# Linear attention: VectorE and ScalarE share the weighing by segments instead of by banks, and three steps change their place

## The chip, the cores and the metric

The kernel runs on one core of a Trainium2 chip. The metric is the device time of one execution in microseconds (us). An execution is one launch of a whole two-layer model block; the stage that the change touches is one of seven and runs from about 50 to 185 us of the span.

## The reference, cut to what matters

The stage is the linear attention of layer 0, on x of shape (8, 256, 128): 8 sequences ("batches" here), 256 tokens, 16 heads of 8. Tokens fall into N = 8 segments of 32. The kernel works on a batch at a time.

```
pq = elu(q) + 1;  pk = elu(k) + 1                       # per head
S_chunk = einsum('bnchk,bnchv->bnhkv', pkc, vc)
S_cum = cumsum(S_chunk, axis=1)                         # boundary_states
inter + intra = causal linear attention, divided by denom = <pq, z> + EPS
x_out = x + attn_out @ Wo.T
sc_cached = (u . m_stack) * scale, masked to past segments;  sc_cur = (u . m_current) * scale
attn_w = softmax([sc_cached, sc_cur])                   # N + 1 gates per token
h_retrieved = einsum('btn,bthk,bnhkv->bthv', gates_cached, pq, boundary_states)
out = gate_current * x_out + h_retrieved
```

The change is about h_retrieved: for every past segment n, pq times the state of n is a row of 128 values for each token, and this row is multiplied ("weighed") by the token's gate for n. A token of the second half of the sequence (tokens 128 to 255, partitions 0 to 127 of `h = 1`) has up to 7 past segments, one of the first half has 3: 7 + 3 = 10 products of 128 values for each partition.

## The kernel before, in words

All instruction streams are written out by hand, one for each engine, with semaphores between them; no planner orders anything. A stage has one function per engine (`lin_tensor`, `lin_scalar`, `lin_gpsimd`, `lin_vector`), each with a `batch(b, ...)` that is unrolled eight times. While batch b is finished, batch b+1 is prepared by the same streams, so the order in `batch` is the order of the work.

**TensorE (PE)**, per batch: `denominators` (L644), `retrieve` (L700: 8 matmuls, into banks 3 to 6; bank 3+g holds 32 of the 128 value columns, for each of the 10 segment slots), `project_out(b-1)` (L708), `turn_y(b+1)` (L591), `scores(b,1)` (L670), `project_in(b+1)` (L603 to L608, writes banks 4 and 5, which hold what was retrieved, and so waits for `ret_used` to reach 2(b+1)), `cumulative_means` (L596), `scores(b,2)`, `values(b,0)` (L682), `turn_means` (L615), `retrieval_scores` (L620), `carried` (L690), `scores(b,3)`, `turn_phi` (L629), `key_sums` (L636), `end_states` (L657), `values(b,1)`, `scores(b+1,0)`. Each `scores(b,k)` fills banks 0 and 1, which VectorE's `mask(b,k)` (L980) must have read before the next `scores`.

**ScalarE (ACT)**, per batch: `invert` (L835 copies the denominators out of bank 2, L837 takes the logarithm, L839 the exponential of its negative), `weigh` (L827: ten ACTIVATEs of 128x64, banks 5 and 6), then `prepare(b+1)`, which starts with `copy_y` (L771, bank 2 to `l_yT`, the input of `project_in`), and goes on with `copy_v` (L786), `add_one` (L795), `copy_means` (L775), `exp_phi` (L800), `copy_g` (L780), `copy_phi` (L805 to L808), `exp_gates` (L815).

**VectorE (DVE)**, per batch: `normalise_batch` (L318), `divide(b-1)` (L1031), `mask(b,0)`, `weigh` (L1002: two TENSOR_TENSORs, 448 and 192 columns, banks 3 and 4), `add_output(b-1)` (L1038, waits for `out_psum`, that is L708), `token_stats` (L278), `mask(b,1)`, `segment_means` (L927, L928), `least_qk` (L936), `mask(b,2)`, `current_scores` (L951, and the COPY L956), `phi` (L943, whose result `turn_phi` waits for), `mask(b,3)`, `gate_scores` (L962, L966), `add_retrieved` (L1012, L1017), `keep_states` (L988, L991), `normalise_gates` (L972, L973), `products` (L1024, input of `denominators`).

**GpSimd (POOL)**, per batch: `sum_retrieved` (L881 to L886, adds up the weighed rows, starts when `ret_used` is 2b+2), `correct_inverse` (L893 to L896), `segment_values(b+1)` (L870, two instructions, whose result `end_states` waits for).

The semaphores that matter: `ret_psum` (retrieve is done), `ret_used` (counts the engines that have finished weighing, two per batch), `gates_done`, `out_psum`, `rec` (the links of the inverse), `yT`, `g`, `pqk`, `a` (masks done).

Of the kernel before, what the change touches and what calls it, by code (L numbers as in the profile page):

```python
# [19 lines left out]
ACT = mybir.ActivationFunctionType  # L20
# [96 lines left out]
def build(nc, x_in, w_in, c_in, out):  # L117
    ctx = ExitStack()
    with ctx:
# [426 lines left out]
        KEPT = NST * SEG  # L546
        ret_banks = banks[:, 3 * 512:(3 + GROUPED) * 512].rearrange("p (g c) -> p g c", g=GROUPED)

        def retrieved(h, groups):

            n = NST if h else FIRST - 1
            at = 0 if h else KEPT
            return ret_banks[:, groups, at:at + n * SEG].rearrange("p g (n v) -> p g n v", n=n)

        def weighed(h, groups):

            n, at = (NST, 0) if h else (FIRST - 1, NST)
            return l_ret[:, at:at + n, groups.start * SEG:groups.stop * SEG].rearrange("p n (g v) -> p g n v", v=SEG)

        def values_of(parity, h):  # L560
            return l_v[parity][:, h * LH * VSTEP:(h + 1) * LH * VSTEP].rearrange("p (k c) -> p k c", c=VSTEP)[:, :, 0:LK]
# [6 lines left out]
        def lin_tensor(pe, S, prev, behind):  # L568
# [154 lines left out]
            def batch(b, parity, first, last):  # L723

                denominators(b)
                retrieve(b, parity)
                if not first:
                    project_out(b - 1)
                if not last:
                    turn_y(b + 1, 1 - parity)  # L730
                scores(b, 1, parity)

                if not last:
                    project_in(b + 1)
                    cumulative_means(b + 1, 1 - parity)
                scores(b, 2, parity)
                values(b, 0, parity)

                if not last:
                    turn_means(b + 1)  # L740
                    retrieval_scores(b + 1)
                carried(b, parity)
                scores(b, 3, parity)

                if not last:
                    turn_phi(b + 1)
                    key_sums(b + 1)
                    end_states(b + 1)
                values(b, 1, parity)
                if not last:  # L750
                    scores(b + 1, 0, 1 - parity)
# [14 lines left out]
        def lin_scalar(act, S, prev):  # L766
            norm_scalar(act, S, 1)

            def copy_y(b):
                act.wait_ge(S["yT_psum"], b + 1)  # L770
                act.activation(l_yT[:], y_to, ACT.Copy).then_inc(S["yT"], 1)  # L771

            def copy_means(b):
                act.wait_ge(S["tails"], b + 1)
                act.activation(l_mcur[:], mean_to.rearrange("p (h d) -> p h d", h=HALVES),  # L775
                               ACT.Copy).then_inc(S["mcur"], 1)

            def copy_g(b):
                act.wait_ge(S["g_psum"], b + 1)
                act.activation(l_g[:], mean_to[:, 0:NSEG], ACT.Copy).then_inc(S["g"], 1)  # L780

            def copy_v(b, parity):

                act.wait_ge(S["proj"], b + 1)
                for h in range(HALVES):
                    ins = act.activation(values_of(parity, h),  # L786
                                         bank[5][:, h * 256:h * 256 + D].rearrange("p (k v) -> p k v", v=LK), ACT.Copy,
                                         scale=scale2[:, bass.ds((b - S["first"]) * HALVES + h, 1)])
                ins.then_inc(S["v"], 1)

            def add_one(b):

                act.wait_ge(S["qk_min"], b + 1)
                for h in range(HALVES):
                    act.activation(l_q1[:, h, :], bank[4][:, h * 256:(h + 1) * 256], ACT.Identity,  # L795
                                         bias=c("ones")[:, 0:1],
                                         scale=scale2[:, bass.ds((b - S["first"]) * HALVES + h, 1)])

            def exp_phi(b):
                act.activation(l_e[:], l_e[:], ACT.Exp).then_inc(S["exp"], 1)  # L800

            def copy_phi(b, parity):

                act.wait_ge(S["pT_psum"], b + 1)
                act.activation(l_pqT[parity][:], bank[6][:, 0:T], ACT.Copy)  # L805
                act.activation(l_pkT[parity][:], bank[6][:, T:2 * T], ACT.Copy)
                for n in range(COPIES):
                    ins = act.activation(l_pqm[parity][:, n, :], bank[6][:, 0:T], ACT.Copy, scale=c("strips")[:, n:n + 1])  # L808
                ins.then_inc(S["masked"], 1)

            def exp_gates(b, parity):

                act.wait_ge(S["mx"], b + 1)
                for h in range(HALVES):
                    ins = act.activation(l_gates[parity][:, h, :], l_sc[:, h, :], ACT.Exp, bias=l_mx[:, h:h + 1],  # L815
                                         accum_out=l_sum[:, h:h + 1])
                ins.then_inc(S["gates"], 1)

            def weigh(b, parity):

                act.wait_ge(S["gates_done"], b + 1)
                act.wait_ge(S["ret_psum"], b + 1)
                wait(act, S["ret_sum"], 4 * b)
                groups = slice(GROUPED // 2, GROUPED)
                for h, count in ((1, NST), (0, FIRST - 1)):
                    for n in range(count):
                        ins = act.activation(weighed(h, groups)[:, :, n, :], retrieved(h, groups)[:, :, n, :], ACT.Copy,  # L827
                                             scale=l_gates[parity][:, h, n:n + 1])
                ins.then_inc(S["ret_used"], 1)

            def invert(b):

                act.wait_ge(S["den_psum"], b + 1)
                wait(act, S["rec"], INVERT * b)
                act.activation(l_den[:], den_to, ACT.Identity, bias=c("eps")).then_inc(S["rec"], 1)  # L835
                act.wait_ge(S["rec"], INVERT * b + 1)
                act.activation(l_ln[:], l_den[:], ACT.Ln).then_inc(S["rec"], 1)  # L837
                act.wait_ge(S["rec"], INVERT * b + 2)
                act.activation(l_raw[:], l_ln[:], ACT.Exp, scale=-1.0).then_inc(S["rec"], 1)  # L839

            def prepare(b, parity):
                copy_y(b)
                copy_v(b, parity)
                add_one(b)
                copy_means(b)
                exp_phi(b)
                copy_g(b)
                copy_phi(b, parity)
                exp_gates(b, parity)

            act.wait_ge(filled, 2)
            prepare(S["first"], 0)

            def batch(b, parity, first, last):
                invert(b)
                weigh(b, parity)
                if not last:
                    prepare(b + 1, 1 - parity)

            every_batch(S, batch)  # L860
# [49 lines left out]
        def lin_vector(dve, S, prev):  # L910
# [84 lines left out]
            def weigh(b, parity):  # L995

                dve.wait_ge(S["gates_done"], b + 1)
                dve.wait_ge(S["ret_psum"], b + 1)
                wait(dve, S["ret_sum"], 4 * b)
                groups = slice(0, GROUPED // 2)  # L1000
                for h, count in ((1, NST), (0, FIRST - 1)):
                    ins = dve.tensor_tensor(weighed(h, groups), retrieved(h, groups),  # L1002
                                            l_gates[parity][:, h, 0:count].unsqueeze(1).unsqueeze(3)
                                            .to_broadcast([P, GROUPED // 2, count, SEG]), ALU.mult)
                ins.then_inc(S["ret_used"], 1)

            def add_retrieved(b, parity):

# [44 lines left out]
            def batch(b, parity, first, last):  # L1053
                if not last:
                    normalise_batch(b + 1, 1 - parity)
                if not first:
                    divide(b - 1)
                mask(b, 0)
                weigh(b, parity)
                if not first:  # L1060
                    add_output(b - 1, 1 - parity)
                    token_stats(dve, S, b - 1)
                mask(b, 1)
                if not last:
                    segment_means(b + 1)
                    least_qk(b + 1)
                mask(b, 2)
                if not last:
                    current_scores(b + 1)
                    phi(b + 1)  # L1070
                mask(b, 3)
                if not last:
                    gate_scores(b + 1)
                add_retrieved(b, parity)
                if not last:
                    keep_states(b + 1)
                    normalise_gates(b + 1, 1 - parity)
                    products(b + 1, 1 - parity)
# [1979 lines left out]
```

## Time and profile before

| | |
|---|---|
| median of 3 runs | 821.91 us (814.12 to 823.18) |
| profiled execution | 819.83 us, span 818.0 us |
| mean granted TensorE clock | 0.972 |
| PE | 759.5 us busy, 93% of the span |
| DVE | 567.6 us, 69% |
| ACT | 405.2 us, 50% |
| POOL | 178.7 us, 22% |
| chain that ended last | PE 79%, DVE 8%, ACT 8%, issue 3%, DMA 1% |

All times in this document are microseconds from the start of the span unless ns is said. "PE" is TensorE's matmuls, "PEld" its weight loads. "Idle before" is the time in which an engine stood still before an instruction, and behind the arrow stands what released it. Instructions are pipelined on an engine, so one can start a little before the one ahead of it has ended; the start-to-start distance is then less than the duration. "issue" is time in which nothing that the profile shows was waited for. In the shares of busy time, PE leads everywhere, but this is a mean over seven stages.

### The profile page before, as it was taken

What the parts mean: (1) busy time and instruction counts of PE and PEld (TensorE: products, weight loads), DVE (VectorE), ACT (ScalarE), POOL (GpSimd) and SP (SyncE); (2) the same over time, 40 slices, a digit from 0 to 9 for tenths busy, and PEclk for the clock granted to TensorE, in tenths of its full rate; (3) what the DMA queues carried; (4) which work ended last, traced back from release to release, by engine and by line L of the source; (5) the groups of instructions that cost most, each with busy time, mean ns of one, the idle gap of its engine ahead of it and who ended that gap; (6) DMA issues with size and microseconds to landing.
All of it is one profiled execution on the core that took longest, in us unless ns stands there. A gap on an engine that the chain in (4) does not pass through costs nothing.

```text
span 818.0 us, 22683 instructions
## 1 busy us (share of the span) xinstructions
PE 759.5 (93%) x8982; PEld 534.8 (65%) x8982; DVE 567.6 (69%) x1624; ACT 405.2 (50%) x1036; POOL 178.7 (22%) x376
## 2 busy tenths in 40 slices
PE   4879899889889999998999799999989999998996
PEld 3845565547767777777777355555557777777785
DVE  4556788874756777776666778878766777776663
ACT  2535555543444544443454277777744444443442
POOL 6003553440100000001256066441200000000000
PEclk9987999988999999999999699999999999999998
DMA  6000000000000000000015213332000000000000
GB/s 240 1 1 1 1 2 2 2 2 1 0 2 2 2 2 2 2 2 2 2 26 154 54 41 100 108 93 57 3 2 2 3 2 2 2 3 2 14 14 27
DMA packets 13768, 20.12 MB, mean 25 GB/s; under 512 B 1504, under 2 KB 12128, under 8 KB 12256
## 3 DMA queue, kind: packets, MB, share of 16 engines
q1 hardware_dynamic: 13520, 18.48, 7.9%
q8 instruction: 72, 1.18, 0.6%
q14 instruction: 32, 0.26, 0.1%
q10 hardware_dynamic: 144, 0.20, 0.1%
HBM read 14.35 MB, written 4.19 MB: 23 GB/s over the span
## 4 chain that ended last, share of the span: by engine, by line
PE 79%; DVE 8%; ACT 8%; issue 3%; DMA 1%; DVEq 0%; SPq 0%; ACTq 0%
PE bank L1971 7%; PE bank L1891 7%; PE bank L1957 6%; PE bank L1211 4%; PE bank L1254 4%; PE bank L1934 4%; PE bank L1898 4%; PE bank L1997 4%; PE bank L1239 3%; PE bank L670 3%; PE bank L2203 2%; PE bank L337 2%; PE bank L2155 2%; PE bank L2142 2%; PE bank L2150 2%
## 5 line engine op out<-in xcount | busy, mean ns | idle before, releaser
L1623 DVE TENSOR_REDUCE arena<-bank 128x2 f32<-128x512 f32 x128 | 86.1, 689 | 22.4 <-PE bank L1211 20.5
L1395 ACT ACTIVATE arena<-bank 128x512 f32<-128x512 f32 x128 | 75.4, 598 | 36.0 <-PE bank L1239 35.4
L2581 DVE TENSOR_REDUCE arena<-bank 128x4 f32<-128x768 f32 x64 | 61.2, 957 | 29.2 <-PE bank L1934 25.4
L2326 ACT ACTIVATE arena<-bank 128x768 f32<-128x768 f32 x64 | 51.9, 811 | 29.7 <-PE bank L1963 29.7
L2498 POOL TENSOR_TENSOR arena<-arena,c_sb 128x8 bf16<-128x8 f32 x32 | 7.3, 227 | 270.4 <-issue 234.6
L1891 PE MATMUL bank<-arena,w_sb 128*128 128x256 f32 x256 | 62.6, 384 | 0.7 <-ACT arena L2283 0.7
L1957 PEld LDWEIGHTS bank<-arena 64*64 64x64 f32 x1024 | 35.1, 132 | 32.2 <-issue 30.7
L1957 PE MATMUL bank<-arena 64*64 64x192 f32 (+1 forms) x1024 | 54.8, 309 | 0.7 <-ACT arena L2326 0.7
L1211 PE MATMUL bank<-arena 72*128 72x256 bf16 x256 | 52.0, 287 | 3.6 <-DVE arena L1623 3.6
L2289 ACT ACTIVATE arena<-bank 128x512 f32<-128x512 f32 x32 | 19.1, 597 | 72.2 <-PE bank L1891 72.2
L1891 PEld LDWEIGHTS bank<-arena,w_sb 128*128 128x128 f32 x256 | 45.5, 190 | 8.7 <-issue 2.5
L1239 PE MATMUL bank<-arena 128*128 128x256 bf16 x256 | 49.9, 277 | 0.3 <-ACT arena L1395 0.2
L2573 DVE TENSOR_SCALAR arena<-bank 128x512 f32<-128x512 f32 x32 | 22.1, 691 | 38.8 <-PE bank L1891 38.3
L980 DVE TENSOR_TENSOR arena<-bank,c_sb 128x1024 f32<-128x1024 f32 x32 | 39.0, 1219 | 14.2 <-PE bank L670 14.2
L1934 PE MATMUL bank<-arena 64*64 64x192 f32 (+1 forms) x1024 | 46.7, 297 | 2.0 <-DVE arena L2581 1.5
L2621 DVE SCALAR_TENSOR_TENSOR arena<-arena,c_sb 16x256 f32<-16x256 f32 x98 | 46.2, 471 | 2.5
L1971 PE MATMUL bank<-arena 128*32 128x192 f32 x1024 | 47.5, 326 | 0.0
L1254 PE MATMUL bank<-arena 128*32 128x256 f32 x512 | 40.7, 391 | 0.0
L670 PE MATMUL bank<-arena 32*128 32x512 f32 x128 | 39.0, 687 | 1.8 <-DVE arena L980 1.5
L1963 PE MATMUL bank<-arena,c_sb 64*64 64x128 bf16 (+1 forms) x512 | 40.1, 228 | 0.0
L1997 PE MATMUL bank<-w_sb,arena 128*128 128x128 f32 x256 | 35.3, 281 | 4.2 <-DVE arena L2637 4.1
L1971 PEld LDWEIGHTS bank<-arena 128*32 128x32 f32 x1024 | 33.2, 110 | 8.5
(309 smaller groups left out, 1759.9 us busy)
## 6 DMA issues: line engine op xcount, KB each, us to landing
arena<-q_dram SPq DMA_DIRECT2D x24, 192.0 KB
arena<-k_dram SPq DMA_DIRECT2D x24, 192.0 KB
w_sb<-w_dram SPq DMA_DIRECT2D x2, 1538.5 KB, 10.9
q_dram<-arena SPq DMA_DIRECT2D x24, 64.0 KB, 2.8
k_dram<-arena SPq DMA_DIRECT2D x24, 64.0 KB, 2.0
x<-x_dram SPq DMA_DIRECT2D x4, 256.0 KB, 4.6
out_dram<-x SPq DMA_DIRECT2D x4, 256.0 KB, 2.3
arena<-arena SPq DMA_DIRECT2D x32, 4.0 KB
```

What stands on the lines that cost most here:

```text
L670: ins = pe.matmul(bank[n][:, :], l_pkT[parity][rows, h * P:(h + 1) * P], l_pqm[parity][rows, :, h * P:(h + 1) * P], start=True, stop=True)
L1211: ins = pe.matmul(bank[s % 2][:, h * T:(h + 1) * T], a_stack[n % 3][0][0:STACK_ROWS, u, h * P:(h + 1) * P], a_stack[n % 3][1][0:STACK_ROWS ...
L1239: ins = pe.matmul(bank[2 + u % 2][:, k * T:(k + 1) * T], a_stack[b % 3][1][:, u, k * P:(k + 1) * P], a_stack[b % 3][0][:, u, :], start=Tru ...
L1254: ins = pe.matmul(bank[4 + n][j * VCOLS:(j + 1) * VCOLS, 0:T], a_v[b % VDEEP][:, at:at + VCOLS], a_pT[:, u % (2 * GROUP), k, :], start=s + ...
L1395: act.activation(a_pT[:, u % (2 * GROUP), :, :].rearrange("p k t -> p (k t)"), bank[2 + u % 2][:, :], ACT.Exp).then_inc(S["p"], 1)
L1623: dve.tensor_reduce(a_mx[:, i % 2, :, u % GROUP], bank[s % 2][:, :].rearrange("p (h k) -> p h k", h=HALVES), AX_X, ALU.max, negate=True).t ...
L1891: ins = pe.matmul(to[:, j * T:(j + 1) * T], w_sb[:, at:at + P], S["light_memory"].zT[b % 2][:], start=True, stop=True)
L1934: ins = pe.matmul(bank[j][cells, at:at + hi - lo], q[rows, pair, wd * WIN:(wd + 1) * WIN], k[rows, pair, lo:hi], start=True, stop=True, sk ...
L1957: pe.matmul(bank[2 + j][cells, at:at + hi - lo], k[rows, pair, wd * WIN:(wd + 1) * WIN], q[rows, pair, lo:hi], start=True, stop=False, ski ...
L1971: ins = pe.matmul(to[u * E_COLS:(u + 1) * E_COLS, h * WIN:h * WIN + KEYS], stationary(h, u), S["light_memory"].p[:, 2 * s + u // 2, u % 2, ...
L1997: ins = pe.matmul(bank[7][:, T + h * D:T + (h + 1) * D], turned[:, k % 2, h * P:(h + 1) * P], w_sb[:, at:at + D], start=k == 0, stop=k == ...
L2581: dve.tensor_reduce(S["light_memory"].mx[:, s, :, :, i].rearrange("p h j -> p j h"), two_banks(0)[:, :, 0:SPAN].rearrange("p j (h k) -> p ...
```

## The change

Four edits, all in the linear attention.

1. The weighing is split by segment slots. VectorE takes slots 0 to 3 (of the second half's seven) in one TENSOR_TENSOR of 512 columns over all four banks; ScalarE takes slots 4 to 9 in six ACTIVATEs of 128 columns, each over all four banks. Since both now read all four banks, VectorE waits until ScalarE has finished (`ret_used` at 2b+1).
2. ScalarE: `copy_y(b+1)` leaves `prepare`, and `invert` is cut in two. The order is now: copy of the denominators, `weigh`, `copy_y(b+1)`, logarithm and exponential, rest of `prepare`. The first batch's `copy_y` stands ahead of its `prepare`, as before.
3. VectorE: `add_output(b-1)` and `token_stats` stand ahead of `weigh`.
4. PE: `carried(b)` stands ahead of `retrieval_scores(b+1)`.

```diff
@@ TensorE, batch
                 if not last:
                     turn_means(b + 1)
+                carried(b, parity)
+                if not last:
                     retrieval_scores(b + 1)
-                carried(b, parity)
                 scores(b, 3, parity)
@@ ScalarE, weigh
-                groups = slice(GROUPED // 2, GROUPED)
-                for h, count in ((1, NST), (0, FIRST - 1)):
-                    for n in range(count):
-                        ins = act.activation(weighed(h, groups)[:, :, n, :], retrieved(h, groups)[:, :, n, :], ACT.Copy,
-                                             scale=l_gates[parity][:, h, n:n + 1])
+                for n in range(BY_VECTOR, NST + FIRST - 1):
+                    h, segment = (1, n) if n < NST else (0, n - NST)
+                    ins = act.activation(weighed(n), retrieved(n), ACT.Copy, scale=l_gates[parity][:, h, segment:segment + 1])
                 ins.then_inc(S["ret_used"], 1)
@@ ScalarE, batch (invert now ends behind L835, invert_rest is L837 and L839)
                 invert(b)
                 weigh(b, parity)
+                if not last:
+                    copy_y(b + 1)
+                invert_rest(b)
                 if not last:
                     prepare(b + 1, 1 - parity)
@@ VectorE, weigh
-                groups = slice(0, GROUPED // 2)
-                for h, count in ((1, NST), (0, FIRST - 1)):
-                    ins = dve.tensor_tensor(weighed(h, groups), retrieved(h, groups),
-                                            l_gates[parity][:, h, 0:count].unsqueeze(1).unsqueeze(3)
-                                            .to_broadcast([P, GROUPED // 2, count, SEG]), ALU.mult)
-                ins.then_inc(S["ret_used"], 1)
+                dve.wait_ge(S["ret_used"], 2 * b + 1)
+                dve.tensor_tensor(l_ret[:, 0:BY_VECTOR, :].rearrange("p n (g v) -> p g n v", v=SEG),
+                                  ret_banks[:, :, 0:BY_VECTOR * SEG].rearrange("p g (n v) -> p g n v", v=SEG),
+                                  l_gates[parity][:, 1, 0:BY_VECTOR].unsqueeze(1).unsqueeze(3)
+                                  .to_broadcast([P, GROUPED, BY_VECTOR, SEG]), ALU.mult).then_inc(S["ret_used"], 1)
@@ VectorE, batch
                 mask(b, 0)
-                weigh(b, parity)
                 if not first:
                     add_output(b - 1, 1 - parity)
                     token_stats(dve, S, b - 1)
+                weigh(b, parity)
                 mask(b, 1)
```

with `BY_VECTOR = 4`, `retrieved(n) = ret_banks[:, :, n*SEG:(n+1)*SEG]` and `weighed(n) = l_ret[:, n, :]` seen as 4 groups of 32.

## Rows read from the trace of the kernel before

**Rows 1.** Busy time by stretch: us, busy and count per engine, granted clock
```profile
80.70:96.40 15.70, 14.18 (x160) 9.13 (x162) 13.08 (x35) 8.94 (x33) 7.31 (x11) 1.00 0.00 1
```

**Rows 2.** Chain of waits through batch 3: start, us, what
```profile
110.40 0.48 ACT arena L835
...
111.68 2.13 ACT arena L827 x10
...
114.14 1.13 PE bank L603 x4
...
118.66 0.33 PE bank L615 x2
...
119.25 0.61 PE bank L620 x4
119.86 0.32 PE bank L690 x2
```

**Rows 3.** Timeline of PE: start, us, idle before; batch 2, then batch 3
```profile
98.47 1.13 PE L603 MATMUL bank<-arena 128*128 128x256 f32 x4 [1.08 <-ACT arena L771]
...
110.29 0.85 PE L700 MATMUL bank<-arena 32*128 32x224 f32 x16
111.08 0.71 PE L708 MATMUL bank<-w_sb,arena 128*128 128x128 f32 x4
```

**Rows 4.** Timeline of DVE, batch 3
```profile
112.29 0.60 DVE L1038 SCALAR_TENSOR_TENSOR x<-bank,arena,x 128x128 f32<-128x128 f32 x2
112.93 0.49 DVE L278 BATCH_NORM_STATS2 stats<-x 128x6 f32<-128x128 f32 x2
113.33 1.21 DVE L980 TENSOR_TENSOR arena<-bank,c_sb 128x1024 f32<-128x1024 f32 x1
```

**Rows 5.** Instruction groups by form, 50 to 185 us: busy, mean ns
```profile
L786 ACT ACTIVATE arena<-bank,scales 128x128 f32<-128x128 f32 x16 | 5.0, 363 | 18.7 <-PE bank L608 18.7
L1002 DVE TENSOR_TENSOR arena<-bank,arena 128x448 f32<-128x448 f32 x8 | 5.0, 620 | 1.7 <-PE bank L700 1.5 <-issue 0.2
L1002 DVE TENSOR_TENSOR arena<-bank,arena 128x192 f32<-128x192 f32 x8 | 2.8, 351 | 0.0
```

**Rows 6.** Timelines of ACT and PE, batches 2 and 0
```profile
100.53 0.62 ACT L786 ACTIVATE arena<-bank,scales 128x128 f32<-128x128 f32 x2 [2.11 <-PE bank L608]
...
61.69 0.60 PE L700 MATMUL bank<-arena 32*128 32x96 f32 x8
...
62.42 2.15 ACT L827 ACTIVATE arena<-bank,arena 128x64 f32<-128x64 f32 x10 [0.15 <-PE bank L700]
...
62.84 2.08 PE L670 MATMUL bank<-arena 32*128 32x512 f32 x4
```

**Rows 7.** Timeline around phi, batch 2, then one COPY of batch 0
```profile
102.90 0.73 POOL L896 TENSOR_TENSOR arena<-arena 128x256 f32<-128x256 f32 x1
103.58 2.35 POOL L870 TENSOR_TENSOR arena<-arena,c_sb 128x512 f32<-128x512 f32 x2
103.70 0.95 DVE L956 COPY arena<-arena 128x2 f32<-128x2 f32 x1
104.56 0.68 DVE L943 TENSOR_TENSOR arena<-arena 128x512 f32<-128x512 f32 x1
105.50 0.66 PE L629 MATMUL bank<-c_sb,arena 128*128 128x128 f32 x4
106.74 0.76 PE L657 MATMUL bank<-arena 128*32 128x128 f32 x24
...
72.35 0.17 DVE L956 COPY arena<-arena 128x2 f32<-128x2 f32 x1
```

**Rows 8.** Timeline of PE in the last batch
```profile
177.07 1.13 PE L670 MATMUL bank<-arena 32*128 32x512 f32 x4 [1.53 <-DVE arena L980]
```

**Rows 9.** Busy time by stretch, cut where the granted clock changes
```profile
55.90:69.60 13.70, 13.40 (x70) 7.61 (x68) 6.48 (x15) 6.59 (x25) 4.54 (x9) 0.50 0.00 1
```

**Rows 10.** Chain of waits, batch 1
```profile
80.33 2.14 ACT arena L827 x10
```

More of the change, by code:

```diff
@@ L547, in build, with retrieved, weighed @@
         ret_banks = banks[:, 3 * 512:(3 + GROUPED) * 512].rearrange("p (g c) -> p g c", g=GROUPED)
[L549 to L558, printed above, removed]
+        BY_VECTOR = 4
+        def retrieved(n):
+            return ret_banks[:, :, n * SEG:(n + 1) * SEG]
+        def weighed(n):
+            return l_ret[:, n, :].rearrange("p (g v) -> p g v", v=SEG)
         def values_of(parity, h):
@@ L835, in invert, with invert_rest @@
                 act.activation(l_den[:], den_to, ACT.Identity, bias=c("eps")).then_inc(S["rec"], 1)
+            def invert_rest(b):
                 act.wait_ge(S["rec"], INVERT * b + 1)
@@ L841, in prepare @@
             def prepare(b, parity):
-                copy_y(b)
                 copy_v(b, parity)
@@ L851, in lin_scalar @@
             act.wait_ge(filled, 2)
+            copy_y(S["first"])
             prepare(S["first"], 0)
```

## The prediction

> **What bounds the kernel now.** I read the chain of waits first, then the timelines of one steady batch, because the busy shares are means over seven stages. In the linear attention a steady batch takes 15.67 us: the ten ACTIVATEs of the weighing start at 80.33 in batch 1 and at 111.68 in batch 3, 31.35 us for two [rows 2, 10]. TensorE is busy for 14.18 of 15.7 us at the full clock, VectorE for 13.08 [rows 1]; so a batch can lose its 1.5 us of TensorE's idle time and little more. The reader should see where that idle time lies. The chain [rows 2] goes from `denominators` to ScalarE, through all of the inverse (from 110.40, with two more functions up to 111.68), through ten ACTIVATEs (2.13 us), through `copy_y`, and only at 114.14 does L603 start. TensorE stands idle for 1.08 us before it in batch 2 [rows 3]. The second gap is small: `turn_means` (L615) ends at 118.99 and L620 starts at 119.25 [rows 2]; for these 0.26 us it waits for ScalarE's copy of its result.
>
> **Part 1: project_in starts earlier (edits 1 to 3).** I lay out batch 3 again. Two paths lead to `ret_used` = 2b+2.
>
> ScalarE: L835 ends at 110.88 [rows 2], `retrieve` ends at 110.29 + 0.85 = 111.14 [rows 3]. In batch 0, where ScalarE did wait for L700, it started at 62.42, 0.13 after 61.69 + 0.60 [rows 6]. So the weighing starts at 111.27 in place of 111.68; logarithm and exponential no longer stand ahead of it. The new form, 128 columns out of four banks with a pointer as scale, is not in the trace. Nearest is L786: 128 columns out of PSUM with a pointer as scale, 363 ns alone [rows 5], two in 0.62 us [rows 6], so 0.257 us from start to start. Six take 5 x 0.257 + 0.363 = 1.65 us, to 112.92. Lower bound of the step: that of half the columns, 2.13 / 10 = 0.213 [rows 2]. Upper bound: no overlap at all, 0.363.
>
> The overlap of 0.106 us comes from a single pair. The Trainium skill (ScalarE: Activation LUTs, "What ACT_TABLE_LOAD costs") gives an ACTIVATE with one pointer operand as about 280 ns and 0.833 ns for each column, with back-to-back ones overlapping by 93 ns; that makes a step of 0.294 us, six would end 0.21 us later than in my sum, and the total gain would be 1.3 us smaller. I take the row's 0.257, since its form is the nearer one.
>
> VectorE: `add_output(b-1)` now waits for `project_out`, which ends at 111.08 + 0.71 = 111.79 [rows 3]; mask(b,0) is done before that. With 0.05 of lag, 0.60 for L1038, 0.04, and 0.49 for L278 [rows 4] it is free at 112.97. Both paths are ready within 0.05 us of each other: neither has slack, and `mask(b,1)` is queued behind the wait.
>
> VectorE's weighing is one instruction of 512 columns in place of two. From 448 columns in 620 ns and 192 in 351 [rows 5], 1.05 ns per column, 512 cost 0.69 us. Bounds: 0.62 (448 columns) and 0.97 (the two old ones without overlap). It runs from 112.98 to 113.67, and L603 starts at 113.72: **0.42 us earlier** than 114.14. TensorE, idle for 1.08 us before L603 today, is free by 113.1. `copy_y` took 0.33 us from the end of the ACTIVATEs to L603 (113.81 to 114.14 [rows 2]); behind 112.92 it ends at 113.25, hidden behind VectorE. So are logarithm and exponential: ScalarE next waits for L608, and in batch 2 stood idle for 2.11 us there [rows 6]. POOL reads the inverse only behind the six instructions of `sum_retrieved`, which start after the weighing.
>
> How often: `project_in` follows in batches 0 to 6. Batch 0 runs at half clock, L670 there ends at 64.92 [rows 6], and L603 follows at once: no gain. Six batches x 0.42 = **2.5 us**. With the bounds: ScalarE at its fastest gains nothing more than 0.1 because VectorE is not free; at its slowest (0.363 a step) with 0.97 for VectorE, L603 starts at 111.27 + 2.18 + 0.05 + 0.97 + 0.05 = 114.52, 0.38 later than now.
>
> The cost: `mask(b,1)` started at 113.33 [rows 4] and now at 113.6, since VectorE waits. In steady batches `scores(b,2)`, which needs that mask done, stands behind all of `project_in`; L603 alone runs from 113.72 to 114.85 and the mask ends at 114.8: free. In the last batch there is no `project_in`, and `scores(7,2)` stood idle for 1.53 us until that mask [rows 8]: **-0.25 us**.
>
> **Part 2: carried in front of retrieval_scores (edit 4).** Two matmuls of 0.32 us [rows 2] fill the 0.26 us in which TensorE waits for `copy_g`. L620 starts at 119.31 in place of 119.25 and L690 is gone from behind it: scores(b,3) comes 0.26 us earlier, seven times: **1.8 us**. `carried` needs nothing late: its inputs are those of `retrieve`, long done. Lower bound zero, if `turn_phi` then waits for phi. That needs a look, because phi is held up today: the COPY L956 takes 0.95 us, while the same COPY took 0.17 in batch 0 with POOL idle [rows 7]. It was asked for at 103.70, just behind the start of POOL's L870 at 103.58, and went through when the first of that line's two instructions was over. Phi ended at 105.24, `turn_phi` started at 105.5.
>
> The Trainium skill (SBUF — State Buffer, "Who interferes with whom") states that such a VectorE copy and a GpSimd operation exclude each other for a whole instruction, whoever starts first; the COPY's 0.95 us beside its 0.17 agrees. The rival on phi below is what this rule would do here.
>
> POOL starts with the end of the weighing: today at 113.81, 0.33 before L603, then at 113.67, 0.05 before it. Seen from L603, POOL is 0.28 later, so the COPY arrives while L896 runs (0.73 us, [rows 7]) and L870 has not begun. At today's boundary between the two L870 a waiting COPY did get in. So I expect it to be through by the end of L896, about 0.6 us sooner than now, and phi with it. L870 then ends some 0.3 us later seen from L603; it ended at 105.93 and `end_states` started at 106.74 [rows 7], 0.8 of slack less the 0.26 gained: enough.
>
> **Sum.** 2.5 + 1.8 - 0.25 = 4.1 us. Profiled execution 819.83, so **815.7 us** (span 813.9). The profiled time is 2.1 under the median of the three runs, which themselves lie 9 us apart; I predict from the profiled one.
>
> **The rivals.**
>
> *Phi is late (0.15).* L870 takes its turn ahead of the waiting COPY, as POOL's instructions follow each other without a gap. Then the COPY ends with the first L870, now 0.28 later, phi at 105.52 in batch 2's times, and `turn_phi`, which could start 0.26 sooner, does not. Six of seven gains of part 2 go: 2.5 + 0.26 - 0.25 = 2.5, **817.3**. For it: today's 0.95 us. Against: what happened at the inner boundary.
>
> *The serial weighing costs more than it saves (0.12, the slower side).* Place: VectorE's wait for ScalarE, in all batches. At the upper prices L603 is 0.38 late in six batches. In batch 0 it starts at 62.42 + 2.18 + 0.05 + 0.97 + 0.05 = 65.67, 0.77 late, and the last batch's mask loses 1.05: 2.3 + 0.8 + 1.05 = 4.1 lost, less 1.8 from part 2, **822.1**. It decides from a sum (six ACTIVATEs plus VectorE's part) of 2.77 us on; I have 2.34. For it: no read over four banks is in the trace. Against: the nearest rows.
>
> *The gain closes elsewhere (0.10).* If another chain stands just behind (VectorE is at 13.08 us of work), the time stays at **819.8**. Against: between L603 and `turn_phi` every wait of the other engines is for TensorE.
>
> *The clock moves (0.13).* From 55.9 to 69.6 us the granted clock is at the lower of its two levels, 1.2 GHz [rows 9]. From batch 0's weighing to batch 1's took 17.91 us in place of 15.67 [rows 6, 10]: 2.2 us for 7.2 us at the low level, so about 4 for all of it. The work comes earlier by 4.1 us at the end of the stage, and the later low stretches can catch more or less of it: 815.7 -/+ 3, **812.5 to 819**. What precedes the first fall is not changed.
>
> **How the numbers follow.** Forecast 0.50, phi 0.15, serial 0.12, nothing 0.10, clock 0.13. The likeliest one's own range is 812.5 to 818.5 (unknown step, unknown lags). With the rivals and the runs' own scatter of 9 us between three, **810 to 822**. About 1%, 8 us, is what a measurement of this kernel can tell from no change. 0.5% is expected, so within 1%: 0.84. Faster by more: 0.12 (clock and scatter on the good side). Slower by more: 0.04 (serial rival and a low stretch together).
>
> **What would show it.** L603 to L603 falls from 15.67 to about 15.0 us in steady batches. Right in part 1: six ACTIVATEs in about 1.65 us starting behind L700 and no longer behind the inverse; VectorE's 0.69 right behind them; L603's idle time is 0.65, released by VectorE and not by ScalarE. Right in part 2: L620 without a wait, the COPY under 0.5 us, L629 without a wait. Wrong: ACTIVATEs from start to start over 0.33, a VectorE weighing over 0.8, a wait of L629 for phi or of L657 for POOL, or the low clock over another stretch.

## The result and the profile after

The changed kernel took 815.49 us (median of 20 runs, 810.63 to 818.61) against 821.71 for the kernel before (20 runs, 813.81 to 823.72). The medians lie 6.2 us apart. The ratio of the two kernels' runs is 0.9939, 95% interval 0.9917 to 0.9961, which is 5.0 us (3.2 to 6.8) faster; the text goes by the ratio. One execution of the kernel before, in a later group of runs, took 1785.93 us and is left out of every mean, median and ratio. The profiled execution took 810.63 us, its span is 808.7 us.

That profiled execution is not a fair partner of the one before, and the page's row of the granted TensorE clock says so, first before, then after:

```profile
PEclk9987999988999999999999699999999999999998
```
```profile
PEclk9998999999999999999999799999999999999998
```

The stretches at the low level add up to 45 us of the span before and to 25 us of this one (mean clock 0.972 and 0.985; 47 and 27 with the 2 us of the last stretch that lie behind the span's end). So of the 9.3 us between the two spans a large part is clock. What the change itself does has to be read where the clock is full in both, in the steady batches.

The chain of waits of the changed kernel through batch 3 (start, us, what):

```profile
106.53 0.70 PE bank L641 x2
...
108.76 0.62 DVE x L1039 x2
...
109.62 0.26 DVE stats L278
...
109.92 0.70 DVE arena L1003
...
110.76 1.10 PE bank L600 x4
...
115.25 0.32 PE bank L612 x2
115.57 0.32 PE bank L687 x2
115.89 0.56 PE bank L617 x4
116.45 1.06 PE bank L667 x4
...
121.60 0.70 PE bank L641 x2
```

From one L641 to the next it is 121.60 - 106.53: a steady batch takes 15.07 us in place of 15.67. ScalarE has left this part of the chain: in [rows 2] the ten ACTIVATEs and `copy_y` stood in front of `project_in` (L603, now L600), and now VectorE's weighing (L1003) does. The timelines of TensorE, ScalarE, VectorE and GpSimd, in this order (idle before, releaser):

```profile
95.68 1.10 PE L600 MATMUL bank<-arena 128*128 128x256 f32 x4 [0.82 <-DVE arena L1003]
...
107.94 0.71 PE L705 MATMUL bank<-w_sb,arena 128*128 128x128 f32 x4
```
```profile
108.13 1.66 ACT L824 ACTIVATE arena<-bank,arena 128x128 f32<-128x128 f32 x6 [0.39 <-PE bank L697]
...
109.91 0.46 ACT L836 ACTIVATE arena<-arena 128x256 f32<-128x256 f32 x1
```
```profile
108.76 0.61 DVE L1039 SCALAR_TENSOR_TENSOR x<-bank,arena,x 128x128 f32<-128x128 f32 x2 [0.31 <-PE bank L705]
109.41 0.49 DVE L278 BATCH_NORM_STATS2 stats<-x 128x6 f32<-128x128 f32 x2
109.92 0.69 DVE L1003 TENSOR_TENSOR arena<-bank,arena 128x512 f32<-128x512 f32 x1
```
```profile
110.69 1.00 POOL L883 TENSOR_TENSOR arena<-arena 128x384 f32<-128x384 f32 x1 [7.34 <-DVE arena L1003]
```

The wait of `project_in` fell from 1.08 [rows 3] to 0.82, the logarithm (L836) now runs behind ScalarE's share of the weighing, and L1039 waits 0.31 for `project_out`. POOL starts at 110.69, 0.07 ahead of `project_in` (L600, at 110.76), where it was 0.33 ahead before. The groups by form, 50 to 185 us (answer to [rows 5]):

```profile
L824 ACT ACTIVATE arena<-bank,arena 128x128 f32<-128x128 f32 x48 | 13.2, 374 | 3.3 <-PE bank L697 3.3
...
L1003 DVE TENSOR_TENSOR arena<-bank,arena 128x512 f32<-128x512 f32 x8 | 5.5, 692 | 2.2 <-ACT arena L824 2.0
```

Six ACTIVATEs take 1.66 us, VectorE's one instruction 0.69. Around phi, batch 2 (answer to [rows 7]):

```profile
100.29 0.73 POOL L898 TENSOR_TENSOR arena<-arena 128x256 f32<-128x256 f32 x1
...
100.89 0.17 DVE L958 COPY arena<-arena 128x2 f32<-128x2 f32 x1
100.97 0.69 DVE L945 TENSOR_TENSOR arena<-arena 128x512 f32<-128x512 f32 x1
100.98 2.38 POOL L872 TENSOR_TENSOR arena<-arena,c_sb 128x512 f32<-128x512 f32 x2
...
102.36 0.66 PE L626 MATMUL bank<-c_sb,arena 128*128 128x128 f32 x4
```

The COPY starts 0.09 ahead of POOL's L872 in place of 0.12 behind L870 [rows 7], and takes 0.17 in place of 0.95.

### The profile page after: what moved, and what is told of

The parts are those of the page before. It is cut to its first block, busy times and chain, and to the rows that moved or that the text cites. A ratio compares the mean times of both kernels' runs of the same rounds, so it can differ in the third digit from the quotient of the medians.

```text
span 808.7 us, 22650 instructions
## 1 busy us (share of the span) xinstructions
PE 752.7 (93%) x8982; PEld 531.2 (66%) x8982; DVE 563.9 (70%) x1616; ACT 401.2 (50%) x1004; POOL 178.7 (22%) x376
## 4 chain that ended last, share of the span: by engine, by line
PE 81%; DVE 9%; ACT 5%; issue 3%; DMA 1%; SPq 0%; DVEq 0%; ACTq 0%
PE bank L1972 7%; PE bank L1892 7%; PE bank L1958 6%; PE bank L1212 4%; PE bank L1255 4%; PE bank L1935 4%; PE bank L1899 4%; PE bank L1998 4%; PE bank L1240 3%; PE bank L667 2%; PE bank L2204 2%; PE bank L337 2%; PE bank L2156 2%; PE bank L2143 2%; PE bank L2151 2%
```

## The experiments

Each kernel's steady batch is cut in two at its full clock: from the first matmul of a batch (`denominators`) to `project_in`, and from there to the first matmul of the next. The numbers are differences of starts in the timeline of PE, the same to 0.02 in all steady batches at the full clock. "Steady" are batches 1 to 6; the edits of the runs are given further down.

| kernel | to project_in | on to the next | batch |
|---|---|---|---|
| before | 4.48 | 11.19 | 15.67 |
| carried_alone (edit 4) | 4.49 | 11.07 | 15.56 |
| carried_and_pool (edit 4, POOL behind phi) | 4.48 | 10.87 | 15.35 |
| scalar_order_alone (edit 2) | 4.09 | 11.20 | 15.29 |
| no_carried_move (edits 1 to 3) | 4.23 | 11.17 | 15.40 |
| bank_split (edits 2, 4) | 4.08 | 11.06 | 15.14 |
| bank_split_no_copy | 4.08 | 10.99 | 15.07 |
| pool_behind_phi (edits 2, 4, POOL behind phi) | 4.08 | 10.87 | 14.95 |
| the change (edits 1 to 4) | 4.22 | 10.85 | 15.07 |
| stats_behind | 4.23 | 10.85 | 15.08 |
| vector_five | 4.10 | 10.85 | 14.96 |
| waits_swapped | 4.03 | 10.88 | 14.91 |

**Theory (order) against rival (clock).** The change run again:

> The changed kernel once more, as the reference of this group. Theory (order): a steady batch takes 15.07 us at the full clock, L600 (project_in) starts 4.23 behind the first matmul of its batch (L641), and at the same mean granted clock the time lies 3 to 4 us under the kernel before. Rival (clock): most of the 9.3 us between the two profiled spans came from the granted clock, whose low stretches added up to 47 us before and 27 us after; then at the same mean clock the two kernels differ by less than 1 us.

Measured: 814.39 us, ratio 0.9915 (0.9888 to 0.9943), batches of 15.07. Over all runs whose mean granted clock was 0.972 or 0.973, the kernel before took 820.3 us (mean of 13), the changed one 816.1 (mean of 12): 4.2 us at the same clock. At 0.976 it was 818.1 (10 runs) and 814.5 (5), 3.6 us, and a straight line through all runs, with one slope for both kernels, gives 3.6 as well. So 3.6 to 4.2 us of the difference are there at the same mean clock, and the rival falls as the main cause. It is not nothing, since 0.001 of mean clock goes with 0.4 to 0.5 us in these runs. A pair of traces with the same low stretches is given by the change's third group of runs, below.

**Edit 4 undone.**

```diff
                     turn_means(b + 1)
-                carried(b, parity)
-                if not last:
                     retrieval_scores(b + 1)
+                carried(b, parity)
```

> The changed kernel with carried behind retrieval_scores again (edit 4 undone). Order theory: the steady batch takes 15.07 + 0.32 = 15.39 us, the seven batches 2.2 us more, and L617 waits 0.27 for ScalarE's copy. Rival (phi or another wait closes the gap): 15.07 to 15.15 us, as something else would have held scores(b,3) or turn_phi.

Measured: 815.49 us, ratio 0.9944 (0.9910 to 0.9978); the batch takes 15.40, and the timeline of PE has the old wait back:

```profile
101.81 0.61 PE L617 MATMUL bank<-arena 128*128 128x8 f32 x4 [0.27 <-ACT arena L777]
```

Edit 4 is worth 0.33 here. The median cannot tell 2 us, the trace can.

**Edits 1 and 3 undone.**

```diff
@@ VectorE, batch
-                if not first:
-                    add_output(b - 1, 1 - parity)
-                    token_stats(dve, S, b - 1)
                 weigh(b, parity)
+                if not first:
+                    add_output(b - 1, 1 - parity)
+                    token_stats(dve, S, b - 1)
@@ both weigh functions: as in the kernel before, by banks, with no wait between the engines
```

> The changed kernel with the weighing split by banks again, so that both engines weigh side by side, and VectorE's add_output and token_stats behind weigh again; ScalarE's new order and the place of carried stay (edits 1 and 3 undone, 2 and 4 kept). Theory (the serial weighing costs): ScalarE's ten ACTIVATEs start 1.60 behind the first matmul and take 2.13, copy_y 0.33 more, project_in starts at 4.06 in place of 4.23, a steady batch takes 14.90 us, and the last batch's mask(b,1) comes 0.5 sooner: 1.5 us less than the changed kernel in all. Rival (the fewer and wider ACTIVATEs are what makes project_in earlier): project_in starts at 4.4 or later and a batch takes 15.2 us or more. In both the COPY of current_scores should take 0.95 again, since POOL starts 0.33 ahead of project_in; if turn_phi then waits for phi, up to 0.1 of the gain is lost.

Measured: 815.75 us, ratio 0.9922 (0.9898 to 0.9946). `project_in` came 0.14 earlier than in the change, as the theory had it, and the COPY took 0.94. But the forecast batch of 14.90 us, and 1.5 us less in all, did not come: 0.21 was lost behind `project_in`, twice what I had allowed, and the batch is 0.07 longer than in the change. Timelines around phi:

```profile
101.68 2.34 POOL L877 TENSOR_TENSOR arena<-arena,c_sb 128x512 f32<-128x512 f32 x2
...
101.80 0.94 DVE L963 COPY arena<-arena 128x2 f32<-128x2 f32 x1
...
102.65 0.68 DVE L950 TENSOR_TENSOR arena<-arena 128x512 f32<-128x512 f32 x1
...
103.48 0.63 PE L629 MATMUL bank<-c_sb,arena 128*128 128x128 f32 x4
```

**Edit 2 alone.**

```diff
             def batch(b, parity, first, last):
-                invert(b)
+                invert(b)          # the copy of the denominators only
                 weigh(b, parity)
+                if not last:
+                    copy_y(b + 1)
+                invert_rest(b)
```

> The kernel before with ScalarE's new order alone (edit 2: weigh and copy_y stand between the copy of the denominators and the logarithm). Theory: project_in 0.42 earlier in six batches, a steady batch 15.67 - 0.42 = 15.25 us, 2.5 us in all. Rival (edit 2 needs edits 1 and 3): 15.5 us or more.

Measured: 814.87 us, ratio 0.9935 (0.9911 to 0.9959), 15.29 a batch, `project_in` at 4.09. All of the earlier start of `project_in` comes from this edit; edits 1 and 3 give 0.13 of it back (4.22).

**Edit 4 alone.**

> The kernel before with edit 4 alone. Edit 4 was worth 0.32 us in each batch with the rest of the change. Theory (phi is late wherever POOL starts 0.33 ahead of project_in): here only 0.11 to 0.14 of it shows, a steady batch takes 15.54 us in place of 15.67, turn_phi waits for VectorE's phi, and the COPY takes 0.95. Rival (edit 4 is worth the same everywhere): 15.35 us.

Measured: 15.56 in the four steady batches at the full clock (822.09 us, one execution at a mean clock of 0.969; two of its steady batches meet a stretch of low clock and take 17.0), and:

```profile
102.59 2.35 POOL L871 TENSOR_TENSOR arena<-arena,c_sb 128x512 f32<-128x512 f32 x2
102.69 0.96 DVE L957 COPY arena<-arena 128x2 f32<-128x2 f32 x1
...
104.39 0.63 PE L629 MATMUL bank<-c_sb,arena 128*128 128x128 f32 x4 [0.15 <-DVE arena L944]
```

The same edit is worth 0.11 here and 0.33 with the rest of the change. It was the prediction's rival on phi that set the price here.

**Is it the COPY?** The two reductions write into `l_sc` themselves, their wait for `gates` moves ahead of them, and the COPY is gone:

> The kernel bank_split without the COPY of current_scores: the two reductions write their sums straight into the columns of l_sc that the COPY filled. Theory (POOL holds up the COPY and with it phi): project_in stays at 4.08 behind the first matmul, but from project_in to the next batch's first matmul it takes 10.85 us, as in the changed kernel, in place of 11.06; a steady batch 14.93 us. Rival (something else in the order by banks, such as the earlier ScalarE or the later mask, makes the 0.21): 15.14 us stays.

Measured: 812.86 us, ratio 0.9927 (0.9896 to 0.9958), but 15.07, not 14.93: half right. The trace shows why:

```profile
102.30 2.28 POOL L877 TENSOR_TENSOR arena<-arena,c_sb 128x512 f32<-128x512 f32 x2
...
102.42 1.47 DVE L950 TENSOR_TENSOR arena<-arena 128x512 f32<-128x512 f32 x1
```

Phi itself now starts behind POOL's instruction and takes 1.47 in place of 0.68. So it was not the COPY as such: without it, phi comes first behind POOL's start, and phi is held up.

**Is it POOL?** One wait puts POOL's two instructions behind phi:

```diff
                 pool.wait_ge(S["v"], b + 1)
+                pool.wait_ge(S["pqk"], b + 1)
                 wait(pool, S["states"], b)
```

> The kernel bank_split with one wait more: POOL's segment_values (the two instructions that now hold up VectorE) starts only when phi is done. Without the COPY it was phi's own TENSOR_TENSOR that took 1.47 in place of 0.68, so the port theory names both. Theory (POOL's read of SBUF holds up VectorE): the COPY takes 0.17, phi 0.68, phi ends 6.0 behind project_in, POOL's two instructions end 1.83 later at 7.85, end_states starts at 8.0 as before; 4.08 + 10.85 = 14.93 us for a steady batch, and with the last batch's sooner mask 1 to 2 us less than the changed kernel. Rival (ScalarE or TensorE makes the 0.21): 15.14 us, or more where end_states now waits for POOL.

Measured: **809.64 us** (808.85 to 812.63, 6 runs), ratio 0.9885 (0.9854 to 0.9916), 14.95 a batch, 10.87 in its second part:

```profile
101.63 0.17 DVE L964 COPY arena<-arena 128x2 f32<-128x2 f32 x1
101.71 0.69 DVE L951 TENSOR_TENSOR arena<-arena 128x512 f32<-128x512 f32 x1
...
102.54 1.83 POOL L878 TENSOR_TENSOR arena<-arena,c_sb 128x512 f32<-128x512 f32 x2 [0.97 <-issue]
```

A wait of 0.97 added to POOL makes the kernel faster. Its two instructions take 1.83 when neither the COPY nor phi runs beside them, and 2.34 when both do. VectorE's mask (L988), which reads a bank, runs beside the second of them here, and neither is longer for it. The rival (TensorE or ScalarE makes the 0.21) falls. `end_states` now waits 0.20 for POOL, but the second part of the batch is only 0.02 longer than in the change. The same wait on the kernel before with edit 4:

> The kernel before with edit 4 and with POOL's segment_values behind phi. With edit 4 alone a steady batch took 15.56 us and turn_phi waited 0.15 for phi. Port theory: 15.67 - 0.32 = 15.35 us, turn_phi without a wait. Rival: 15.56 us.

Measured: 15.35 (817.21 us, one execution), with `turn_phi` not waiting. Delaying POOL removed the loss in both kernels in which it was tried.

The Trainium skill (SBUF — State Buffer, "Who interferes with whom") names both as cases that contend with GpSimd: a VectorE copy in a two-port mode, and a VectorE instruction with two SBUF inputs beside a GpSimd instruction that reads SBUF. The traces agree with the price of each: 0.95 in place of 0.17 for the COPY, 1.47 in place of 0.68 for phi; and where VectorE was first, POOL's 2.38 in place of 1.83. In which mode the COPY ran, no run here shows.

**What holds project_in at 4.22?** Three runs on the path over both engines. First, `token_stats` alone behind `weigh`:

> The changed kernel with token_stats alone behind weigh. Theory (VectorE, not ScalarE, ends the wait: its bn_stats end 0.1 after ScalarE's last ACTIVATE): project_in 0.09 earlier, 4.14, a steady batch 14.98 us. Rival (ScalarE ends it): 15.07 us.

Measured: 15.08, `project_in` at 4.23 (816.39 us, one execution). My theory fell: VectorE was not the last one, ScalarE was. Then five slots for each engine, `token_stats` still behind:

```diff
-        BY_VECTOR = 4
+        BY_VECTOR = 5
```

> The changed kernel with token_stats behind VectorE's weighing, and five of the ten segment slots on VectorE, five on ScalarE. Theory (VectorE's own queue and ScalarE's six ACTIVATEs share the lateness of project_in): ScalarE ends its five at 1.60 + 4 x 0.257 + 0.363 = 2.99 behind the first matmul, VectorE weighs 640 columns in 0.82 us, project_in starts at 4.00 in place of 4.22, a steady batch takes 14.85 us. Rival (VectorE takes longer per column over four banks, or its later mask and token_stats hold up the batch): 15.0 us or more.

Measured: 14.96, `project_in` at 4.10 in place of the forecast 4.00 (815.47 us, ratio 0.9947, 0.9917 to 0.9978). The durations were as forecast (1.40 and 0.82); 0.10 was missing, in the lags between engines. So I looked at how the waits are listed:

```diff
@@ TensorE, project_in
-                pe.wait_ge(S["yT"], b + 1)
                 wait(pe, S["ret_used"], 2 * b)
+                pe.wait_ge(S["yT"], b + 1)
@@ VectorE, weigh
+                dve.wait_ge(S["ret_used"], 2 * b + 1)
                 dve.wait_ge(S["gates_done"], b + 1)
                 dve.wait_ge(S["ret_psum"], b + 1)
                 wait(dve, S["ret_sum"], 4 * b)
-                dve.wait_ge(S["ret_used"], 2 * b + 1)
```

> The changed kernel with the same waits in another order: VectorE's weigh waits for ret_used (ScalarE) first and for the others behind it, and project_in waits for ret_used first and for yT behind it. From ScalarE's last ACTIVATE to VectorE's weighing it was 0.13, from that to project_in 0.15, where a wait for yT took 0.05. Theory (the wait that ends last should stand first in the list): both fall to 0.05, project_in at 4.05, a steady batch 14.90 us. Rival (the lag belongs to the engines or to the instruction): 15.07 us.

Measured: 14.91, `project_in` at 4.03. This is one execution at a mean clock of 0.982, 810.32 us, so its time is not set beside the medians. Timelines of ACT, DVE and PE:

```profile
95.05 1.66 ACT L824 ACTIVATE arena<-bank,arena 128x128 f32<-128x128 f32 x6 [0.39 <-PE bank L697]
```
```profile
96.74 0.69 DVE L1003 TENSOR_TENSOR arena<-bank,arena 128x512 f32<-128x512 f32 x1
```
```profile
97.48 1.13 PE L600 MATMUL bank<-arena 128*128 128x256 f32 x4 [0.63 <-DVE arena L1003]
```

ScalarE ends at 96.71 and VectorE starts at 96.74, a lag of 0.03 (0.13 in the change). VectorE ends at 97.43 and TensorE starts 0.05 later (0.15 in the change). The same waits in another order bring `project_in` 0.19 forward and shorten the batch by 0.16. Both lists were changed in one run, but each lag is read by itself.

**Beside each other, on the same chip:**

> The changed kernel again, beside pool_behind_phi on the same chip. 15.07 us for a steady batch; time 1 to 2 us over pool_behind_phi, which the medians can only just tell.

Measured: 815.27 us (12 runs), ratio 0.9950 (0.9927 to 0.9973), against 809.64 for pool_behind_phi. The medians are 5.6 us apart, far more than forecast; the two profiled spans are 6.7 us apart, and those can be added up. Six steady batches give 0.7, batch 0 another 0.7 (18.81 and 18.13 us, both partly at the low clock), the last batch's sooner mask 0.5. Another 4.1 us lie in the rest of the last batch: there the changed kernel's profile has a stretch of 10 us at the low level, and that of pool_behind_phi has none. The remaining 0.7 lie outside the stage and were not looked into. The runs' mean clocks were 0.979 and 0.975, worth about 2 us. Two runs of pool_behind_phi at 0.974 took 812.1 and 812.6, two of the kernel before at 0.974 took 820.0 and 820.1, so that its gain is not clock alone. The profile of waits_swapped has no low stretch there either, that of vector_five, with batches as short as those of pool_behind_phi, has one. Whether the order of work brings the missing stretch about, or chance over six runs, stays open.

## Why the prediction came out as it did

The forecast of 815.7 us met 815.5, and the direction and "within 1%" held. But the sum behind it was 4.1 us, and its terms were off in both directions. The third profile of the change has low stretches like those of the kernel before (45.6 and 45.3 us of the spans in sum; the two around this stage start at 55.3 and 174.7 us against 55.9 and 178.8, and are equally long), so the two can be set side by side: spans of 814.2 and 818.0, 3.8 us.

- **Part 1, project_in 0.42 earlier: the term was mis-sized, 0.26 measured.** The durations were right: 1.66 us for the six ACTIVATEs (forecast 1.65), a start 1.60 behind the first matmul (1.61), 0.69 for VectorE. What failed is the step that put 0.05 for each handover. They took 0.13 and 0.15; with the wait that ends last at the head of both lists in place of their end, waits_swapped got back 0.19. 6 x 0.26 = 1.6 us in place of 2.5. By the overlap of back-to-back ACTIVATEs that the Trainium skill states (ScalarE: Activation LUTs, "What ACT_TABLE_LOAD costs"), the six would have ended 0.21 later, an estimate from its figures. The trace does not agree: they took 1.66, as the row had it.
- **Which edit brings it: missed.** I credited edits 1 to 3 together. Edit 2 alone brings 0.39. The segment split and its wait cost 0.13 of that. Their use lies in part 2: POOL starts with VectorE's end, later seen from `project_in`, and so the COPY gets in ahead of it. The prediction had that mechanism, but did not see that it was the only gain from edits 1 and 3. Beside bank_split it is worth 0.21 a batch, so that the two edits bring 0.07 a batch in all.
- **Batch 0, no gain: nearly right.** At the low clock `project_in` came 0.15 later and the batch took 18.81 in place of 18.68, in the third profile.
- **The last batch, -0.25: mis-sized.** From its first matmul to mask(7,1) it was 3.46 (172.35 to 175.81) and is 4.00 (166.81 to 170.81): -0.54. I took the old mask's place from a steady batch (3.67), where VectorE has a normalise more to do. The shift at the stage's end is the same: from that first matmul to the last L1038 it took 17.38, and 17.90 to L1039 in the third profile.
- **Part 2, 0.26 a batch: 0.34 measured.** The gap closed as forecast. It gave 0.27, and the four matmuls of L617 took 0.56 in place of 0.61 in the chain, together all the 0.32 of `carried`. That phi would be in time was right, and its reason nearly: the COPY did not have to wait for L898's end, it ran beside the last 0.13 us of it.
- **The sum.** 6 x 0.60 = 3.6, less 0.13 and 0.5, is 3.0 us within the stage (2.9 from the two traces), in place of 4.1. The other 0.9 us of the pair lie outside: 0.5 ahead of the stage (its first matmul at 59.63 and 59.10), 0.4 behind it, neither looked into.
- **The clock.** Rival in the prediction, partner in the result. Over all runs the mean clock was 0.973 before (56 runs) and 0.976 with the change (38). At 0.4 to 0.5 us for 0.001 that is about 1 us of the 5. That the change brings it is not shown.
- **Rival "phi is late":** wrong for this change, right for each order in which POOL keeps its old place. **Rival "serial weighing costs more than it saves":** it did not come, but it was nearer than I thought: the serial weighing costs 0.13 a batch and saves 0.21 elsewhere, and the rival had no such saving.

The median of before was 821.7, 1.9 us over the profiled execution from which I summed. The sum was 1.1 us too high within the stage, while 0.9 us came from outside it and about 1 us from the clock. That the forecast fell on the median of after to 0.2 us is luck; the part of the forecast that the mechanism bears out is some 3 us within the stage.

## What to carry to other kernels

When work is split between engines, look at when the third engine then starts: here a wait that started POOL 0.3 us later, seen from `project_in`, saved 0.2 us a batch on VectorE's path and cost 0.13 elsewhere. A wait of POOL alone, put into bank_split on purpose, saved as much without that cost and gave the lowest median measured (0.9885, part of it clock). Cut one period of the steady loop in two at a fixed instruction and compare those numbers between traces; medians that move by 4 us with the clock cannot tell edits worth 0.1 us a batch. In a list of waits, try the one that ends last at the head: here that gave 0.16 us a batch, in one execution.

## What the runs showed of the hardware that was not expected

- A handover is not one number: 0.03 to 0.05 us where the late wait stood first in its list, 0.13 (ScalarE to VectorE) and 0.15 (VectorE to TensorE) where it stood last behind waits already met.
- ACTIVATEs of 128 columns out of four banks (32 each) cost about what 128 columns out of one cost: 374 ns alone against 363 [rows 5], 0.26 from start to start. VectorE's 512 columns over four banks took 692 ns, the line through [rows 5] gives 687.
- POOL's instruction holds up even a VectorE instruction of two columns for its whole rest: in the kernel before the first instruction of L870 ends at 104.62 and the COPY at 104.65, 0.8 us later than it would alone; started 0.09 us ahead of POOL, the same instruction passes freely.
